# Four graph-attention layers on one core: x and eight adjacency tiles are loaded ahead of the later layers' weights

**Profile.** How to read it: one execution, slowest core, us unless ns; L and a number is a source line. 1 busy time by engine, 2 the same in 40 slices (tenths; PEclk the granted TensorE clock), 3 DMA queues, 4 the chain that set the end, 5 groups by cost and what they waited for, 6 DMA issues and landing times.

```text
span 734.1 us, 20158 instructions
## 1 busy us (share of the span) xinstructions
PE 596.4 (81%) x8696; PEld 554.2 (75%) x8696; DVE 607.4 (83%) x1187; ACT 583.3 (79%) x697; POOL 39.2 (5%) x22
## 2 busy tenths in 40 slices
PE   3577888778786798979796888979897888989890
PEld 2576778667675798979695778979797888979790
DVE  2899999999989788687879788687779778788974
ACT  1787886879779787888888797888888896989960
POOL 0000010020200100000010100000010100000010
PEclk9789999999999999999999999999998999999996
DMA  5999999898740000000000000000000000000000
GB/s 135 411 409 393 325 310 371 317 341 306 260 163 1 2 2 1 3 1 3 1 2 2 2 2 1 3 1 3 1 2 2 2 1 2 17 2 16 2 16 17
DMA packets 27948, 70.68 MB, mean 96 GB/s; under 512 B 11472, under 2 KB 11472, under 8 KB 27856
## 3 DMA queue, kind: packets, MB, share of 16 engines
q1 hardware_dynamic: 27856, 69.37, 26.4%
HBM read 68.31 MB, written 1.05 MB: 94 GB/s over the span
## 4 chain that ended last, share of the span: by engine, by line
DVE 31%; PE 27%; ACT 22%; issue 9%; DMA 4%; POOL 4%; SPq 2%; POOLq 0%; DVEq 0%; ACTq 0%
PE ps L955 22%; ACT steps L1048 18%; DVE edges L1365 7%; DVE mask L1208 7%; DVE edges L1370 6%; DMA stage<-in_adjT_dram 4%; POOL small L665 4%; DVE sums L605 4%; DVE steps L1338 2%; PE ps L1002 1%; PE ps L863 1%; PE ps L969 1%; DVE stage L1284 1%; ACT sums L1098 1%; ACT srow L1129 1%
## 5 line engine op out<-in xcount | busy, mean ns | idle before, releaser
L955 PE MATMUL ps<-vals,edges 128*128 128x130 f16 x8192 | 525.0, 222 | 101.9 <-DVE edges L1365 76.9
L955 PEld LDWEIGHTS ps<-vals,edges 128*128 128x128 fp8e4 x8192 | 489.1, 97 | 137.7 <-DVE edges L1365 73.1
L1048 ACT ACTIVATE steps<-srow,cols 128x1024 fp8e4<-128x1024 f32 x464 | 495.6, 1139 | 0.0
L1365 DVE SCALAR_TENSOR_TENSOR edges<-steps,mask 128x512 uint32<-128x512 uint32 x256 | 176.2, 688 | 46.1 <-PE ps L955 19.9
L1370 DVE TENSOR_TENSOR edges<-steps,mask 128x512 uint32<-128x512 uint32 x256 | 175.8, 687 | 1.8 <-PE ps L955 1.1
L665 POOL TENSOR_TENSOR small<-small,halfneg 128x8 f32<-128x8 f32 x16 | 38.5, 2409 | 685.6 <-DVE small L658 685.6
L1208 DVE TENSOR_SCALAR mask<-mask 128x1024 fp8e4<-128x1024 int32 x82 | 56.4, 690 | 0.6 <-DMA mask<-in_adjT_dram 0.6
L1129 ACT ACTIVATE srow<-ps 128x512 f32<-128x512 f32 x30 | 17.9, 596 | 49.0 <-PE ps L870 48.8
L605 DVE SCALAR_TENSOR_TENSOR sums<-ps,cols,sums 128x130 f32<-128x130 f32 x128 | 34.8, 347 | 14.7 <-ACT sums L1098 14.5
L1338 DVE TENSOR_SCALAR steps<-srow,cols 128x1024 fp8e4<-128x1024 f32 x48 | 35.9, 748 | 0.1
L1208 DVE TENSOR_SCALAR mask<-stage 128x1024 fp8e4<-128x1024 int32 x46 | 31.8, 691 | 3.4 <-DMA stage<-in_adjT_dram 3.2
(11 more groups left out here) (78 smaller groups left out, 247.2 us busy)
## 6 DMA issues: line engine op xcount, KB each, us to landing
mask<-in_adjT_dram SPq DMA_DIRECT2D x82, 512.0 KB, 6.5
stage<-in_adjT_dram SPq DMA_DIRECT2D x46, 512.0 KB, 6.1
x<-in_x_dram SPq DMA_DIRECT2D x4, 256.0 KB, 4.3
out_dram<-x SPq DMA_DIRECT2D x8, 128.0 KB, 2.1
wall<-in_W_dram SPq DMA_DIRECT2D x6, 16.0 KB, 2.0
sums<-in_a_dram SPq DMA_DIRECT2D x4, 0.5 KB, 2.0
sums<-in_WT_dram SPq DMA_DIRECT2D x3, 16.0 KB, 2.0
```

Source lines behind the costliest of these rows:

```text
L955: last = nc.tensor.matmul(sums, m.edges[:, slot, u, b * P:(b + 1) * P], vals[:, t, part::2, :], start=t == 0 and n == 0, stop=t == NB - 1, ...
L1048: last = nc.scalar.activation(m.steps[:, c % TRING, u, :], m.srow[:, g % 2, :], ACT.Relu, scale=-1.0, bias=d_column(g, last_layer)[:, t:t ...
L1365: nc.vector.scalar_tensor_tensor(edges32[:, slot], steps32[:, tslot], EDGE_WORD, mask, ALU.bitwise_xor, ALU.bitwise_and).then_inc(edges_re ...
```

**Old kernel.**

| what | value |
|---|---|
| median of 3 runs | 736.27 us (736.2 to 736.61) |
| profiled execution, its span | 735.87 us, 734.1 us |
| busy: VectorE, TensorE, ScalarE | 607.4, 596.4, 583.3 us |
| mask from adjacency, on VectorE | 128 tiles, 56.4 + 31.8 us |
| 512 KB adjacency load, issue to landing (median) | 6.1 to 6.5 us |
| 16 KB weight load, issue to landing (median) | 2.0 us |

**Computes.**

```python
def layer(x, adj, W, a):                       # W: 64x64, a: 128x1
    Wh = x @ W
    e = leaky_relu((Wh @ a[:64]) + (Wh @ a[64:]).T)
    attention = softmax(where(adj > 0, e, -9e15), axis=1)
    return elu(attention @ Wh)
for each layer: x = layernorm(x + layer(x, adj, W, a))
```

**Modification.** x and the first eight adjacency tiles are issued first on the sync queue; the weights of layers 1 and 3 and the vectors of layers 1 to 3 (nine loads) follow, then the rest of the adjacency. Layer 0's weights and vector (four loads) are issued on ScalarE's queue. TensorE makes layer 0's score weights between the transposes, and the other layers' after the weights' largest square is spread, in the first group. ScalarE's squares of the weights move into the first group too. The landing places of the transposed weights and vectors move from the sums to the second score row.

```diff
+LOADS_FIRST = 8
+        w_first = sem("w_first")
...
-        wT = flat_sums[0:D, 0:3 * D].rearrange("p (n c) -> p n c", n=3)
-        avec = flat_sums[0:D, 4 * D:4 * D + 2 * L].rearrange("p (l n) -> p l n", l=L)
+        wT = m.srow[0:D, 1, 0:3 * D].rearrange("p (n c) -> p n c", n=3)
+        avec = m.srow[0:D, 1, 4 * D:4 * D + 2 * L].rearrange("p (l n) -> p l n", l=L)
...
         def _(sp):
-            for n, l in enumerate((0, 1, 3)):
-                for u in range(2):
-                    sp.dma_start(m.wall[u * D:(u + 1) * D, l, H_COL:], ws[n]).then_inc(w_loaded, 16)
-                sp.dma_start(wT[:, n, :], wTs[n]).then_inc(w_loaded, 16)
-            for l in range(L):
-                sp.dma_start(avec[:, l, :], avecs[l]).then_inc(w_loaded, 16)
             for n in range(XPARTS):
                 b = NB // XPARTS
                 sp.dma_start(m.x[:, n * b:(n + 1) * b, :], x_v[n]).then_inc(x_loaded[n], 16)
-            for n in range(WG * NB):
+
+            def load(n):
                 slot, before = adj_slots[n]
                 if before >= 0:
                     sp.wait_ge(masked, before + 1)
                     sp.wait_ge(adj_loaded[slot], 16 * (loads_in_slot(n) - 1))
                 sp.dma_start(stage_of(n), adj_v[n // NB, n % NB]).then_inc(adj_loaded[slot], 16)
+
+            for n in range(LOADS_FIRST):
+                load(n)
+            for n, l in ((1, 1), (2, 3)):
+                for u in range(2):
+                    sp.dma_start(m.wall[u * D:(u + 1) * D, l, H_COL:], ws[n]).then_inc(w_loaded, 16)
+                sp.dma_start(wT[:, n, :], wTs[n]).then_inc(w_loaded, 16)
+            for l in range(1, L):
+                sp.dma_start(avec[:, l, :], avecs[l]).then_inc(w_loaded, 16)
+            for n in range(LOADS_FIRST, WG * NB):
+                load(n)
...
         def _(pe):
-            pe.wait_ge(w_loaded, 208)
             pe.wait_ge(ident_ready, 1)
...
-            pe.wait_ge(wa_ready, 1)
...
             for v in range(G):
+                if v == G // 2:
+                    pe.wait_ge(w_first, 64)
+                    score_weights(0, 0).then_inc(wa_in_psum, 1)
+                if v == SETUP_BANK:
+                    pe.wait_ge(wa_ready, 1)
                 pe.wait_ge(x_loaded[v * XPARTS // G], 16)
                 transposes(v * GB, GB // 2, v).then_inc(i_xT_in_psum, 1)
...
+                pe.wait_ge(w_loaded, 144)
+                for l in range(1, L):
+                    last = score_weights(l, 3 * P + 2 * l)
+                last.then_inc(wsquare_in_psum, 1)
...
         def _(act):
+            for u in range(2):
+                act.dma_start(m.wall[u * D:(u + 1) * D, 0, H_COL:], ws[0]).then_inc(w_first, 16)
+            act.dma_start(wT[:, 0, :], wTs[0]).then_inc(w_first, 16)
+            act.dma_start(avec[:, 0, :], avecs[0]).then_inc(w_first, 16)
...
                             if c == 0:
                                 split(l, 0, True)
+                                act.wait_ge(w_loaded, 144)
+                                act.wait_ge(wa_ready, 1)
+                                nc.scalar.activation(w_squares, m.wall[0:D, 1:L, H_COL:], ACT.Square, scale=D ** 0.5
+                                                     ).then_inc(wsquare_ready, 1)
...
         def _(dve):
-            dve.wait_ge(w_loaded, 208)
+            copy_xT(1)
+            copy_xT(3)
+            dve.wait_ge(w_first, 64)
             dve.wait_ge(wa_in_psum, 1)
+            nc.vector.tensor_copy(m.wall[:, 0, 0:2], m.ps[:, SETUP_BANK, 0:2]).then_inc(wa_ready, 1)
             dve.wait_ge(wa_ready, 1)
             weights(0).then_inc(w_ready, 1)
+            copy_xT(5)
+            copy_xT(7)
...
                     dve.wait_ge(wsquare_in_psum, 1)
+                    for c in range(2):
+                        nc.vector.tensor_copy(m.wall[:, 1:L, c], m.ps[:, SETUP_BANK, 3 * P + 2:3 * P + 2 * L].rearrange(
+                            "p (l c) -> p l c", c=2)[:, :, c])
```

More of the change, by code:

```diff
@@ L841, in _, with score_weights @@
         def _(pe):
-            pe.wait_ge(w_loaded, 208)
             pe.wait_ge(ident_ready, 1)
-            for l in range(L):
+            def score_weights(l, col):
                 wt = m.ident[0:D, 0:D] if l == 2 else wT[:, (0, 1, None, 2)[l], :]
                 for u in range(2):
-                    last = nc.tensor.matmul(m.ps[u * D:(u + 1) * D, 0, 2 * l:2 * l + 2], wt, avec[:, l, :],
+                    last = nc.tensor.matmul(m.ps[u * D:(u + 1) * D, SETUP_BANK, col:col + 2], wt, avec[:, l, :],
                                             start=True, stop=True, skip_group_check=True)
-            last.then_inc(wa_in_psum, 1)
-            pe.wait_ge(wa_ready, 1)
+                return last
             def transposes(first_block, pairs, bank):
@@ L892, in spread_wsquare @@
                 nc.tensor.matmul(m.ps[:, SETUP_BANK, P:P + (L - 1) * D], m.one[0:D, :].to_broadcast([D, P]),
-                                 w_squares.rearrange("p l n -> p (l n)"), start=True, stop=True, skip_group_check=True
-                                 ).then_inc(wsquare_in_psum, 1)
+                                 w_squares.rearrange("p l n -> p (l n)"), start=True, stop=True, skip_group_check=True)
+                pe.wait_ge(w_loaded, 144)
+                for l in range(1, L):
+                    last = score_weights(l, 3 * P + 2 * l)
+                last.then_inc(wsquare_in_psum, 1)
             def spread_next(l, g, half, last_layer):
@@ L1057, in _ @@
                 copy_proj(n, n).then_inc(i_proj_ready, 1)
-            act.wait_ge(wa_ready, 1)
-            nc.scalar.activation(w_squares, m.wall[0:D, 1:L, H_COL:], ACT.Square, scale=D ** 0.5).then_inc(wsquare_ready, 1)
             def make_v(l, part, first):
@@ L1227, in _, with copy_xT @@
             param(0, 0, 5)
-            dve.wait_ge(w_loaded, 208)
+            def copy_xT(n):
+                dve.wait_ge(i_xT_in_psum, n + 1)
+                nc.vector.tensor_copy(xT_all[:, n * GB // 2 * P:(n + 1) * GB // 2 * P], m.ps[:, n, 0:GB // 2 * P]
+                                      ).then_inc(i_xT_ready[1], 1)
+            copy_xT(1)
+            copy_xT(3)
+            dve.wait_ge(w_first, 64)
             dve.wait_ge(wa_in_psum, 1)
[L1230 to L1233, removed]
+            nc.vector.tensor_copy(m.wall[:, 0, 0:2], m.ps[:, SETUP_BANK, 0:2]).then_inc(wa_ready, 1)
             dve.wait_ge(wa_ready, 1)
             weights(0).then_inc(w_ready, 1)
-            for n in range(1, G, 2):
-                dve.wait_ge(i_xT_in_psum, n + 1)
-                nc.vector.tensor_copy(xT_all[:, n * GB // 2 * P:(n + 1) * GB // 2 * P], m.ps[:, n, 0:GB // 2 * P]).then_inc(i_xT_ready[1], 1)
+            copy_xT(5)
+            copy_xT(7)
             for n in range(EARLY_MASKS[0]):
```

**Forecast.** The prediction took transfers to bind the first layer's start and VectorE the rest from about 30 us. Issuing x 8.28 us earlier, less 0.6 for small packets, left 7.6 us: 728.7 us, range 727.2 to 731.3.

**Effect.** Change in run time: -0.92%.

The median went from 736.61 to 730.14 us (five runs each); the medians differ by 6.5 us. The ratio over all runs is 0.9908, 95% interval 0.9891 to 0.9925, which is 6.8 us of 736.6, with an interval from 5.5 to 8.0. The time lies inside the predicted range. The profiled execution took 729.24 us, its span 727.2, 6.9 less than before.

What follows compares the result with a forecast made beforehand.

Steps and rivals of the forecast that it cites:

- The main cause: At the kernel's start, x is issued at about 0.74 us instead of 9.02, 8.28 us earlier, and eight tiles move as much.
- The transfers pace the start, VectorE the rest: First layer: transfers bind the start and tiles pace VectorE up to 32 us; VectorE is full from about 30 us on.
- No hole in the stream: Behind x, eight tiles take some 10 us to move and are issued in about 5, covering 5.8 us of weight issue.
- The mis-sized term: Between tiles seven and eight, the nine weight loads' small packets delay the next tiles by an estimated 0.6 us.
- The sum: At the first layer's start, 8.28 us gained less 0.6 leaves 7.6 us, which should reach the end.
- The later weights: The remaining weights, loaded behind eight tiles, land near 19.5 us and are asked for near 21.
- The way to a slower kernel: In the first group, late loads stall ScalarE and TensorE, costing 7.6 us and one more: about 737.5 us; slower 0.02.
- The first layer's loads: Four loads on ScalarE's queue end at about 3.3 us, land near 5.3 and are needed only near 6.5.

**Why the prediction was right, and which term was too small.**

- **The main cause was the one forecast.** x and the adjacency begin 8.3 us earlier (x issued at 0.74 us instead of 9.02) because thirteen small weight loads, 0.64 us of issue each, no longer stand ahead of them on the sync queue. The first edges come 6.62 us earlier (24.63 against 31.25), and the median fell from 736.61 to 730.14 us. With nine of the loads put back ahead of x and everything else of the change kept, x was issued 2.57 us earlier than in the kernel before, the first edges came 2.57 us earlier, and the gain shrank to 2.45 us (733.62 against 736.07). So the moved score-weight work brings nothing that shows, and the second queue only the earlier issue that it gives x.
- **The transfers pace the start, VectorE the rest: this held after the change, and only just before it.** With x early but no tile ahead of the nine loads the projections started as early as after the change (9.03 us), yet the first mask, VectorE's work on the first tile, waited 4.46 us for that tile. The time was 734.09 us, 2.0 below the kernel before, and the first tile was issued 2.13 us earlier than there: early x without early tiles brought nothing that shows. The prediction let the tiles pace VectorE up to 32 us in the kernel before. There VectorE in fact worked without a wait from the score row at 23.17 us to the first edges at 31.25, and the tile that the chain of waits names landed at 32.00, when VectorE came free for it (32.02). The two limits stood level. From the first edges on, the lead of the whole change stayed at 6.6 us through the first layer (6.61, 6.62, 6.63 at the ends of its first three groups), and 6.9 us arrived at the end of the span. The 0.3 us on top appear in the second layer (6.56 us at the end of its second group, 6.88 at the end of its third); their cause is not shown.
- **No hole in the stream: this held.** Eight tiles were issued by 9.0 us and were still moving when the nine loads had been issued at 14.7; the transfer engines show nine tenths in every slice from 2.7 us on. With no tile ahead of the loads the same view shows them nearly idle from about 7 to 11 us.
- **The mis-sized term: the delay from the nine loads' share of the engines, put at 0.6 us by an estimate that named no rows, measured 1.2 to 1.4.** Between 17 and 21 us the busy engines moved 286 GB/s; without the nine loads, with zeros written in their place, it was 411, a loss of 1.2 us in 4. VectorE's masks, one for each tile, say the same: from the second to the twelfth took 12.90 us before (19.12 to 32.02), 14.16 after (11.15 to 25.31) and 12.74 without the loads (11.71 to 24.45). At the 410 GB/s of the tiles the nine loads, 97.5 KB, would have taken some 0.24 us; they cost five times that. The trace's packet records, one for each piece that a transfer engine moves, divide this loss. The loads' own 576 packets, of 256 and 8 bytes, held the sixteen engines for 0.54 us on average, close to the forecast. The tiles' 4 KB packets that started in the same 4 us took 228 ns on average, against 161 without the loads, and 255 of them were moved instead of 401. So the larger part of the loss is that the tiles' packets ran slower beside the small ones and just after them; why they did is not shown. The Trainium skill's page "DMA: Bandwidth & Descriptors", section Bandwidth, says under a table of loads issued by GpSimd that "Transfers under 64 KB are descriptor-dominated"; these, of 0.5 and 16 KB on the sync queue, agree in that they cost far more than their bytes. Whether the price goes by the load (1.2 / 9 = 0.13 us each) or by the packet was not tried.
- **Not all of that term reaches the time, because the setup had slipped too.** The sum let all of x's 8.28 us through the setup. The score row, where the setup ends, came only 7.42 us earlier (15.75 against 23.17): TensorE waited 0.36 us for the first layer's score vector, and the projections took 5.86 us instead of 5.37, for a cause that is not shown. Without the nine loads VectorE worked without a wait from the score row to the first edges at 23.84, 7.41 us earlier than before, so the setup allowed no more than this. With the loads they came at 24.63. So the loads' place in the stream costs 0.8 us there, not 1.2, and 0.6 by VectorE's last x of the kernel (718.71 against 718.11).
- **A loss on the tiles' side that was not in the sum.** The second mask came 7.97 us earlier, 0.3 less than x's issue. From x's issue to that mask took 10.10 us before, 10.41 after, 10.98 without the nine loads and 9.48 with them ahead of x; these four single executions differ by more than the 0.3, and it has no cause shown here. With it the tiles' side closes: 8.28 - 0.31 - 1.26 = 6.71 us at the twelfth mask, beside 6.62 at the first edges.
- **The later weights caused no stall.** They were forecast near 19.5 us and wanted near 21; the last was issued at 14.1 and landed by 21.0 at the latest (at most 6.9 us each), and ScalarE's squares of the weights ran at 21.43 without idle time ahead of them. TensorE made the other score weights until 23.6 and then waited 1.90 us for the first edges, so this work was off the path. The way to a slower kernel that was named, a stall in the first group, did not come about.
- **The first layer's loads landed later than forecast.** They were put near 5.3 us from the 2.0 us that a weight load took to land when alone; beside x they took 3.2 to 4.2 us, and TensorE waited for the last until 6.92. It cost TensorE 0.36 us, a part of the setup's slip; after the change the first edges waited for a tile and not for the setup. The Trainium skill's page "DMA: Bandwidth & Descriptors", section "Issuing engines are not separate DMA queues", says that loads started by different engines run on the same DMA engines, and that a second issuing engine saves only issue time. The trace agrees: the four issues ran beside x's, about 0.6 us each, and their landing took longer. ScalarE's table load moved behind them, from 0.74 to 3.28 us, and still ended before its first copy at 5.02.

**What to carry to other kernels.**

When the first stretch is paced by a stream of loads, what counts is when the stream's first bytes are issued: every small load ahead of it delays them by its issue time, here 0.64 us each. Put the small loads behind enough large ones to cover their issue (here eight of 512 KB, with none the gain was 2 us instead of 6.5), and price them by what they take from a full stream, not by their bytes. Then look up whether the engine behind the stream waits at that point: only the part that it waits for counts. Follow the setup as well to the point where it meets the stream: here only 7.4 of the 8.3 us came through it, which would have been the next limit.

**What the runs showed of the hardware that was not expected.**

Nine small loads, 97.5 KB in all, took 1.2 us from a stream at 411 GB/s in which the 16 engines read as busy all the while: the busy share did not fall, the GB/s did (286). Their own packets account for 0.54 us of it; the tiles' 4 KB packets took 228 ns instead of 161 meanwhile. A stream's health is read from the bytes moved. A 16 KB load landed in 2.0 us alone, in 3.2 to 3.8 beside x and in 7.3 to 9.2 behind eight tiles of 512 KB, so its own time to landing says little of what it costs.
